# Weights loaded raw into the place of their low halves, without a ring, and new orders for rows 1 and 2

## The edit

Each chunk of weights is loaded straight into the part of its weight tensor where its low half will stand; the high half is written to its own part, and the low half over the raw data. The ring, and with it every wait of a load for a split, is gone. SyncE issues all 11 chunks of wkd, wkv and wq one after the other behind the AdaLN weights. The 8 chunks of wo are issued by ScalarE, in its own queue, in three places of its program, after the last AdaLN product. Splits of GpSimd's two chunks go to VectorE. The kv chunk comes after five q chunks. ScalarE's, VectorE's and SyncE's orders for rows 0 to 2 are rewritten, and one more step of ScalarE and VectorE is written out by hand; the loops are as before.

```diff
+        with ExitStack() as early:
+            wq_raw = early.enter_context(nc.sbuf_tensor("wq_raw", [P, PARTS, KC, C], F32))
         wq = sb("wq", [P, PARTS, KC, C], F32R)
...
-        CHUNKS = ([("kd", k) for k in range(0, KC, per)] + [("kv", 0)] + [("q", k) for k in range(KC)]
-                  + [("o", k) for k in range(KC)])
-        POOLS = [("o", 1), ("o", 3)]
+        CHUNKS = ([("kd", k) for k in range(0, KC, per)] + [("q", k) for k in range(5)] + [("kv", 0)]
+                  + [("q", k) for k in range(5, KC)] + [("o", k) for k in range(KC)])
...
             def load_chunk(n):
                 kind, k = CHUNKS[n]
-                if n >= RING:
-                    sp.wait_ge(*split_done(CHUNKS[n - RING]))
...
-                sp.dma_start(ring[:, ring_slot(CHUNKS[n]), :], src).then_inc(chunk_loaded[n % RING], 16)
+                sp.dma_start(raw_of(CHUNKS[n]), src).then_inc(chunk_loaded[n], 16)
...
-            load_chunks(0, 4)
+            load_chunks(0, 10)
+            spread_x(1)
             sp.wait_ge(mod_ready, 2)
             sp.dma_start(mod_dram, mod_all[:, :, :]).then_inc(mod_stored, 16)
-            load_chunk(5)
-            spread_x(1)
-            load_chunks(6, 8)
             load_x(2)
-            load_chunk(9)
             spread_ckv(0)
-            load_chunks(10, 11)
             load_mod(2)
-            load_chunk(12)
             spread_k(0)
-            load_chunks(13, 15)
             spread_q(0, 0)
             spread_ckv(1)
             spread_x(2)
-            load_chunks(16, 17)
             load_x(3)
             spread_q(0, 1)
-            load_chunk(18)
...
+            def load_out_weights(first, last):
+                act.wait_ge(ada_done, ADA)
+                for n in range(first, last + 1):
+                    act.dma_start(raw_of(CHUNKS[n]), w_o[CHUNKS[n][1], :, :]).then_inc(chunk_loaded[n], 16)
...
-            split_chunks_hi(2, 6)
+            split_chunks_hi(2, 7)
+            load_out_weights(11, 12)
             modulate_lower(1)
-            split_chunks_hi(7, 8)
+            load_out_weights(13, 14)
+            split_chunks_hi(8, 9)
             split_ckvt_hi(0)
-            split_chunks_hi(9, 10)
+            split_chunks_hi(10, 11)
+            load_out_weights(15, 18)
             copy_v(0, 0)
...
             split_qt_hi(1, 0)
+            split_ckvt_hi(2)
             split_y_hi(0, 0)
+            exps(1, 0)
+            split_qt_hi(1, 1)
+            exps(1, 1)
+            exps(1, 2)
+            split_y_hi(0, 1)
+            exps(1, 3)
+            modulate_lower(3)
+            split_kt_hi(2)
+            copy_v(2, 0)
+            split_qt_hi(2, 0)
+            split_y_hi(1, 0)
...
-            for i in range(4, 6):
-                slot(i, i % 2)
+            slot(5, 1)
...
             square_ckv(2)
             split_kt_lo(1)
+            square_q(1, 1)
+            square_p(0, 1)
             split_chunk_lo(17)
             split_chunk_lo(18)
             normalise(3)
-            square_q(1, 1)
-            square_p(0, 1)
             square_x(3)
+            maxima(1, 0)
+            split_y_lo(0, 0)
             row_stats(4)
             halves_counted(4)
-            maxima(1, 0)
+            maxima(1, 1)
             aggregate(4)
-            split_y_lo(0, 0)
+            invert(1, 0)
+            maxima(1, 2)
+            turn_k(2)
+            maxima(1, 3)
+            normalise(4)
+            square_p(1, 0)
+            split_y_lo(0, 1)
...
-            for i in range(2, 4):
-                slot(i)
+            slot(3)
```

More of the change, by code:

```diff
@@ L17 @@
 LN_EPS = 1e-5
-RING = 5
 SQ = 32
@@ L51, in adaln_gqa_attention @@
             ada_w = early.enter_context(nc.sbuf_tensor("ada_w", [P, ADA, C], F32))
+        with ExitStack() as early:
+            wo_raw = early.enter_context(nc.sbuf_tensor("wo_raw", [P, PARTS, KC, C], F32))
         wo = sb("wo", [P, PARTS, KC, C], F32R)
+        with ExitStack() as early:
+            wkd_raw = early.enter_context(nc.sbuf_tensor("wkd_raw", [P, PARTS, KC, LATENT], F32))
         wkd = sb("wkd", [P, PARTS, KC, LATENT], F32R)
+        with ExitStack() as early:
+            wkv_raw = early.enter_context(nc.sbuf_tensor("wkv_raw", [P, PARTS, KL, 2 * LATENT], F32))
         wkv = sb("wkv", [P, PARTS, KL, 2 * LATENT], F32R)
@@ L88, in adaln_gqa_attention @@
         inv_sums = sb("inv_sums", [P, KV * PER_KV])
-        with ExitStack() as early:
-            ring = early.enter_context(nc.sbuf_tensor("ring", [P, RING, C], F32))
         pa = sb("pa", [P, 2, PER_KV, P])
@@ L122, in adaln_gqa_attention @@
         ada_loaded = sems("ada_loaded", KC)
-        chunk_loaded = sems("chunk_loaded", RING)
+        chunk_loaded = sems("chunk_loaded", 2 * KC + 3)
         ident_zero = sem("ident_zero")
@@ L134, in adaln_gqa_attention @@
         lo_split = sem("lo_split")
-        pool_split = sem("pool_split")
         x_loaded = sem("x_loaded")
@@ L191, in adaln_gqa_attention, with place_of, raw_of, half_of @@
         per = C // LATENT
-        CHUNKS = ([("kd", k) for k in range(0, KC, per)] + [("kv", 0)] + [("q", k) for k in range(KC)]
-                  + [("o", k) for k in range(KC)])
-        POOLS = [("o", 1), ("o", 3)]
-        LOWS = [c for c in CHUNKS if c not in POOLS]
+        CHUNKS = ([("kd", k) for k in range(0, KC, per)] + [("q", k) for k in range(5)] + [("kv", 0)]
+                  + [("q", k) for k in range(5, KC)] + [("o", k) for k in range(KC)])
         def split_done(chunk):
[L198 to L208, removed]
+            return lo_split, CHUNKS.index(chunk) + 1
+        def place_of(chunk, tensors, part):
             kind, k = chunk
             if kind == "kd":
-                return lambda part: wkd[:, part, k:k + per, :].rearrange("p k n -> p (k n)")
+                return tensors[kind][:, part, k:k + per, :].rearrange("p k n -> p (k n)")
             if kind == "kv":
-                return lambda part: wkv[:, part, :, :].rearrange("p k n -> p (k n)")
-            weight = wq if kind == "q" else wo
-            return lambda part: weight[:, part, k, :]
+                return tensors[kind][:, part, :, :].rearrange("p k n -> p (k n)")
+            return tensors[kind][:, part, k, :]
+        def raw_of(chunk):
+            return place_of(chunk, {"kd": wkd_raw, "kv": wkv_raw, "q": wq_raw, "o": wo_raw}, 1)
+        def half_of(chunk, high):
+            return place_of(chunk, {"kd": wkd, "kv": wkv, "q": wq, "o": wo}, 1 - high)
         def live(b):
@@ L300, in load_res @@
                         sp.wait_ge(out_stored, 32 * b)
-                    else:
-                        sp.wait_ge(*split_done(("o", KC - 1)))
                     sp.dma_start(res[:, :], x[bass.ds(b, 1), :, :].rearrange("a t c -> (a t) c")).then_inc(res_loaded, 16)
@@ L315, in load_chunk @@
                 kind, k = CHUNKS[n]
-                if n >= RING:
-                    sp.wait_ge(*split_done(CHUNKS[n - RING]))
-                src = {"kd": lambda: w_kd[k // per, :, :], "kv": lambda: w_kv,
-                       "q": lambda: w_q[k, :, :], "o": lambda: w_o[k, :, :]}[kind]()
-                sp.dma_start(ring[:, ring_slot(CHUNKS[n]), :], src).then_inc(chunk_loaded[n % RING], 16)
+                src = {"kd": lambda: w_kd[k // per, :, :], "kv": lambda: w_kv, "q": lambda: w_q[k, :, :]}[kind]()
+                sp.dma_start(raw_of(CHUNKS[n]), src).then_inc(chunk_loaded[n], 16)
             def load_chunks(first, last):
@@ L491, in out_product @@
                     if not again(b) and n == 0 and half == 0:
-                        pe.wait_ge(*split_done(POOLS[-1]))
-                        pe.wait_ge(*split_done(LOWS[-1]))
+                        pe.wait_ge(*split_done(CHUNKS[-1]))
                     if half == 0:
@@ L562, in split_hi @@
             def split_hi(chunk):
[L563 to L566, removed]
+                act.wait_ge(chunk_loaded[CHUNKS.index(chunk)], 16)
+                act.activation(half_of(chunk, 1), raw_of(chunk), ACT.Copy).then_inc(hi_split, 1)
+            def load_out_weights(first, last):
+                act.wait_ge(ada_done, ADA)
+                for n in range(first, last + 1):
+                    act.dma_start(raw_of(CHUNKS[n]), w_o[CHUNKS[n][1], :, :]).then_inc(chunk_loaded[n], 16)
             def modulate_lower(b):
@@ L622, in exps @@
                         act.wait_ge(pv_done[p], 2 * b)
-                    else:
-                        act.wait_ge(*split_done(CHUNKS[3 * RING - 1 + p]))
                     for r in range(4):
@@ L637, in split_y_hi @@
                         act.wait_ge(out_done[1], b)
-                    else:
-                        act.wait_ge(*split_done(CHUNKS[3 * RING + 1]))
                     act.activation(yt[:, 0, p, :, :].rearrange("p j (i b) -> p i j b", b=SQ),
@@ L652, in _ @@
                            ).then_inc(h_lower_hi, 1)
-            split_chunks_hi(2, 6)
+            split_chunks_hi(2, 7)
+            load_out_weights(11, 12)
```

(71 more changed lines are left out.)

## What the kernel has to compute

```python
proj = t_emb @ W_ada.T + b_ada                       # one modulation per row
scale, shift = proj[:, :C], proj[:, C:]
h = (x - mu) * rsqrt(var + 1e-5)
h = h * (1.0 + scale[:, None, :]) + shift[:, None, :]
q = h @ Wq.T                                         # 16 heads of 64
c_kv = h @ Wkd.T                                     # latent of 256
k = c_kv @ Wku.T; v = c_kv @ Wvu.T                   # 4 kv heads of 64
q = q * cos + rotate_half(q) * sin                   # k likewise
attn = softmax(q @ k.T / sqrt(64))                   # T = 128: the mask hides nothing
y = attn @ v
return x + y @ Wo.T
```

## The kernel as it stood

| | before |
|---|---|
| median of 3 runs | 2108.24 us (2107.18 to 2109.17) |
| profiled execution, its own time | 2106.71 us |
| its span | 2104.9 us |
| busy: TensorE / VectorE / GpSimd / ScalarE | 2046.5 / 1364.6 / 967.0 / 839.6 us |
| TensorE on the chain that ended last | 95% |
| transfer rate, first fortieth of the span / mean | 348 / 129 GB/s |

### Profiler output for the unedited kernel

How to read it: one execution, slowest core, us unless ns; L and a number is a source line. 1 busy time by engine, 2 the same in 40 slices (tenths; PEclk the granted TensorE clock), 3 DMA queues, 4 the chain that set the end, 5 groups by cost and what they waited for, 6 DMA issues and landing times.

```text
span 2104.9 us, 33864 instructions
## 1 busy us (share of the span) xinstructions
PE 2046.5 (97%) x10184; PEld 1633.9 (78%) x10184; DVE 1364.6 (65%) x2456; ACT 839.6 (40%) x2837; POOL 967.0 (46%) x779
## 2 busy tenths in 40 slices
PE   6779999999999999999999999999999999999998
PEld 3658888888788788788788788788788788788775
DVE  5856666666666666666666666666666666666653
ACT  2433433443443443443443343343343343343342
POOL 1634454454444444444444444445445445445432
PEclk8989999999999999999999999999999999999999
DMA  9444454454454454454454454454454454454443
GB/s 348 126 120 113 126 137 112 125 137 114 124 137 115 123 138 114 124 139 114 123 140 114 122 142 114 120 143 114 120 142 118 118 139 120 118 138 121 114 110 90
DMA packets 308323, 271.80 MB, mean 129 GB/s; under 512 B 107856, under 2 KB 271824, under 8 KB 307280
## 3 DMA queue, kind: packets, MB, share of 16 engines
q1 hardware_dynamic: 308304, 271.58, 48.7%
HBM read 86.37 MB, written 34.08 MB: 57 GB/s over the span
## 4 chain that ended last, share of the span: by engine, by line
PE 95%; DVE 2%; DMA 1%; SPq 1%; POOL 1%; issue 0%; ACT 0%; DVEq 0%; ACTq 0%; POOLq 0%
PE bank_g L398 17%; PE bank_a L398 17%; PE bank_h L398 16%; PE bank_b L398 16%; PE bank_c L398 14%; PE bank_h L486 3%; PE bank_g L486 3%; PE bank_a L470 2%; PE bank_e L470 2%; PE bank_d L470 2%; PE bank_f L470 2%; DMA ada_w<-in_w_ada 1%; SPq L241 1%; DMA xs<-in_x 0%; DMA q_raw<-qsq 0%
## 5 line engine op out<-in xcount | busy, mean ns | idle before, releaser
L1054 POOL TENSOR_TENSOR q_nat<-q_nat,turned 128x512 f32<-128x512 f32 x128 | 206.8, 1616 | 635.5 <-DVE turned L773 635.5
L398 PE MATMUL bank_g<-wo,yt 128*128 128x512 f32 x1536 | 379.6, 396 | 0.0
L398 PE MATMUL bank_h<-wo,yt 128*128 128x512 f32 x1536 | 372.4, 391 | 0.0
L398 PEld LDWEIGHTS bank_g<-wo,yt 128*128 128x128 f32 x1536 | 283.9, 188 | 110.4 <-issue 51.9
L398 PE MATMUL bank_b<-wq,ht 128*128 128x512 f32 x1536 | 361.9, 390 | 3.6 <-DVE turned L773 3.6
L398 PE MATMUL bank_a<-wq,ht 128*128 128x512 f32 x1536 | 360.3, 389 | 4.6 <-DVE wq L885 2.8
L398 PEld LDWEIGHTS bank_a<-wq,ht 128*128 128x128 f32 x1536 | 288.5, 188 | 66.4 <-DVE wq L885 3.7
L398 PEld LDWEIGHTS bank_b<-wq,ht 128*128 128x128 f32 x1536 | 284.2, 188 | 60.7 <-issue 4.0
L398 PEld LDWEIGHTS bank_h<-wo,yt 128*128 128x128 f32 x1536 | 284.3, 188 | 59.4 <-issue 1.6
L614 ACT ACTIVATE qt<-q_raw 128x512 fp32r<-128x512 f32 x128 | 144.6, 1130 | 443.0 <-DMA q_raw<-qsq 443.0
L398 PEld LDWEIGHTS bank_c<-wkd,ht 128*128 128x128 f32 x1536 | 191.2, 194 | 59.6 <-issue 49.5
(11 more groups left out here) (102 smaller groups left out, 2924.7 us busy)
## 6 DMA issues: line engine op xcount, KB each, us to landing
xs<-in_x SPq DMA_DIRECT2D x64, 512.0 KB, 3.9
xt<-xsq SPq DMA_DIRECT2D x256, 128.0 KB, 2.8
q_raw<-qsq SPq DMA_DIRECT2D x512, 64.0 KB, 2.1
pa<-psq SPq DMA_DIRECT2D x256, 128.0 KB, 2.6
pb<-psq SPq DMA_DIRECT2D x256, 128.0 KB, 2.7
res<-in_x SPq DMA_DIRECT2D x64, 512.0 KB, 3.5
out_y<-res SPq DMA_DIRECT2D x128, 256.0 KB, 2.8
ada_w<-in_w_ada SPq DMA_DIRECT2D x8, 1024.0 KB, 11.6
```

The source lines that it names most:

```text
L398: mm = pe.matmul(bank_ap, stationary(s, k), moving(m, k), start=(k == n_k[0] and (s, m) == PASSES[0]), stop=(k == n_k[1] and (s, m) == PAS ...
L1054: pool.tensor_tensor(q_nat[:, :], q_nat[:, :], turned[:, :], ALU.add).then_inc(q_added[n], 1)
```

## Forecast, written ahead of the run

TensorE was taken to bound the kernel, so only its entry into the steady loops, at the first output product, could move. Gains of 3 + 2 + 11 = 16 us, less 2 us, gave 14 us: 2094 us, range 2086 to 2103.

## On the chip

Run time went down by 0.51%.

| | before | after |
|---|---|---|
| median of 5 runs | 2107.78 us (2105.86 to 2109.17) | 2096.88 us (2095.79 to 2098.01) |
| ratio to before, 95% interval | | 0.9949 [0.9934, 0.9963] |
| profiled execution, its own time / span | 2106.71 / 2104.9 us | 2098.01 / 2096.2 us |
| first output product starts | 124.62 us | 114.26 us |
| from there to the end of the span | 1980.3 us | 1981.9 us |

The change made the kernel 10.9 us faster by the medians. The last row is the first thing to read: everything behind the first output product takes the same time to within 1.6 us (1980.3 to 1981.9 us in the traces of all eight kernels of this study), so the gain lies ahead of it, where TensorE comes 10.36 us sooner.

The account below looks back on a forecast made before the run.

Parts of the forecast that it names:

- TensorE bounds the steady loop, so only its entry can move: From row 3 on TensorE never idles; only its first output product's start, 124.62 us, can move.
- The main cause: row 4's x no longer holds up row 1's softmax: Before kv_product(2): the 14.82 us wait goes once ckv split and maximum move ahead; start near 106 us.
- the three moves that the prediction counted here: ckv split ahead of exps(1, 0), maximum ahead of row_stats(4), row 1's second-half q squares earlier; together about 11 us.
- About 11 us: Stretch from row 2's kv product to the first output product, forecast to start near 113 instead of 124.62 us.
- About 3 us: q chunks before the first scores: the ring's waits, 1.72 and 1.1 us, go when chunks are issued at once.
- perhaps 2 us: First scores: part of their 3.56 us wait goes as q_raw no longer queues behind three output-weight chunks.
- 2 us taken off: VectorE, nearly full, takes over two splits from GpSimd, 1.2 us each; a deduction from the 16 us sum.
- 3 us net: Early gains before row 1's stretch: 3 us for q chunks plus 2 us for first scores, less 2 us.
- the list of waits: Four long TensorE waits before the first output product: 1.72 and 1.1 us (ring), 3.56 us (scores), 14.82 us (kv_product(2)).
- one pair of scores: The scores ahead of the first output product, counted at 2.7 us with a cold clock.
- The way to the other side: Second-queue loads delay small spreads, row 2's probabilities come late, holes reopen: about 2113 us; chance of slower 0.05.

Follow-up runs that it names:

- all eight kernels of this study: The kernel before (2107.78 us), the changed kernel (2096.88 us) and six follow-up variants of one or the other, measured from 2097.21 to 2108.35 us.
- the same 23 runs: 23 more runs of the unchanged kernel before, median 2107.07 us, against which the first four follow-up experiments were set.

## Review

### Why the prediction was right, and which of its terms were too large

**TensorE bounds the steady loop, so only its entry can move.** Right. TensorE is busy for 32.00 of 32 us of the loop before and after, and all traces take 1980.3 to 1981.9 us from the first output product to the end. That product starts at 124.62 us before and 114.26 us after.

**The main cause: row 4's x no longer holds up row 1's softmax.** Right, and it is what made the kernel faster. Before, VectorE's first maximum of row 1 stood behind the statistics of row 4, whose x landed at 113.97 us; the exponentials waited for it, and behind them in ScalarE's order stood both the ckv split and the split of row 1's second q half that TensorE needed next. With only that maximum (and the low half of y) moved ahead of the statistics, the old kernel took 2100.57 us instead of 2107.07 us: 6.5 us of the 10.2 by which the changed kernel (2096.88 us) is faster than the same 23 runs. With all the new order and the old ring it took 2098.78 us. With the new loads and the old order it took 2105.30 us, and TensorE's wait was back at 15.86 us. With only the ckv split moved, the wait named in the profile fell from 14.82 to 0.71 us and the time stayed (2108.35 us): both splits hung on the same maximum. Of the three moves that the prediction counted here, the ckv split ahead, the maximum ahead and the squares of q ahead, the maximum carries the gain: from the start of the pv product of row 0 (probabilities times v) to that of the first output product TensorE took 21.83 us before, 14.05 us with the maximum alone and 14.22 us with all three.

**"About 11 us" for that stretch.** Too large: 8.7 us (10.36 us less the 1.68 us by which TensorE was ahead at its start), and 7.6 us with the order alone. The step that failed is that q of row 1's second half, landing near 106.5 us, is split near 109 us, as if ScalarE were free for it. In the kernel after it landed near 104.5 us, even ahead of that, but ScalarE split it only at 107.55 us, because it stands behind the exponentials of row 1, and these waited until 106.17 us for a maximum that VectorE reached after two weight splits (2.85 us), a normalise and a transpose. That is 3 us of the 6.13 us that TensorE waits there. The two halves of the split itself took 1.12 us on ScalarE and 1.51 us on GpSimd, about the 2.5 us that the step had allowed from landing to done; the wait was missing. The same question, what stands ahead on the engine and what does that wait for, had been asked of the ckv split and not of the split next to it.

**"About 3 us" for the q chunks and "perhaps 2 us" for the first scores, 2 us taken off.** 3 us net were expected. At the pv product of row 0 1.7 us of lead were left (1.8 us in time by the run with the new loads and the old order). Both effects came. The q stalls shrank from 1.72 and 1.11 us to 0.86 us. The q that the first scores wait for landed at 69.97 us instead of 72.28 us, no longer behind three output-weight chunks, and the wait of 3.56 us before these scores is gone. (It is not all the transfer's: with the ring and the same order up to there it was 0.64 to 2.12 us in the three traces in which the q product ahead of it ran slower.) When TensorE began the next q product it was 3.80 us ahead. What the two splits that VectorE took over cost was not measured apart.

The step that failed is the list of waits: it named four, and left out 2.81 us before the q product of row 1 (for VectorE) and 1.98 us before the ckv product of row 2 (for GpSimd's low half of h). At the second the kernel after waits 3.13 us. VectorE's copy of the high half came 3.75 us sooner (83.73 and 87.48 us), but GpSimd took up the low half only 2.45 us sooner (85.81 and 88.26 us): the inverse deviation of row 3 and a part of the probabilities, which it runs ahead of it, ended at 85.84 us (86.81 us before) and now held it up. The lead fell there from 3.80 to 2.46 us, and to 1.68 us by the pv product.

Ahead of that, the ring's wait was exchanged for others. The spreads of row 1's x had landed in 3.0 us (median) behind the ring's loads; behind 11 chunks and beside two loads of the second queue they took 6.1 us, 8.7 us at most, and VectorE and ScalarE got that x at 48.78 us. Then VectorE's work for row 2 stood ahead of turning k, and TensorE waited 2.21 us for the copy of v. Lifting either alone made the kernel no faster: with the normalising of row 2 moved back, the ckv product of row 1 came 2.06 us sooner and the next q product 0.30 us (2097.21 us in all); with the two loads moved back, x came 3.15 us sooner and the ckv split 1.71 us later (2098.48 us).

The Trainium skill, page "DMA: Bandwidth & Descriptors", section "Issuing engines are not separate DMA queues", says that transfers started by different engines run on the same 16 DMA engines and interleave, so that a second issuing engine saves only the issue time. The traces agree: x landed 3.15 us sooner when two 512 KB loads of the other queue were out of its way.

**TensorE's clock, which the prediction counted only for one pair of scores.** It took on one side and gave on the other. After the waits of 2.21 and 1.82 us the q product of row 1 ran 7.31 us instead of 5.69 us, at a granted clock of 0.79 in 67 to 75 us. The scores and the kv product behind it then ran 0.88, 0.88 and 1.55 us instead of 1.65, 1.48 and 2.76 us, where the kernel before was granted 0.57 (76 to 83 us). The run with the loads alone paid on neither side (5.73, then 0.98, 0.88 and 1.66 us), after a wait of 3.04 us.

**How far one trace carries.** The four kernels with the ring run the same program up to about 98 us, and their pv product of row 0 starts at 102.79, 102.36, 102.17 and 103.92 us. That spread of 1.75 us is as large as the early lead of 1.68 us. The two kernels with the new loads and this same early order start it at 101.11 and 100.01 us, so the lead is there, but its size is known only roughly (1.8 us in time, interval 0.4 to 4.2 us).

**The way to the other side**, the second queue's loads holding up the small spreads so much that holes reopen after the first output product, did not come: the spreads were held up, but in the kernel after TensorE waits for nothing from that product to 2030 us.

**The sum.** 14 us were forecast (2094 us), 10.9 us measured (2096.88 us), inside 2086 to 2103 us. 11 us of it were 8.7 us, and 3 us net were 1.7 us.

### What to carry to other kernels

The engine named beside a wait says what came last, not what the wait is worth. Before pricing the removal, follow each input of the next few products back through its engine's order, and ask of each what stands ahead of it and what that waits for; here two inputs hung on one maximum, and moving the one named brought nothing. Work that waits for a late transfer belongs behind work that others wait for. And a load that is no longer held back by a ring still shares the transfer engines: here the small transfers beside them took 6.1 us instead of 3.0 us.

### What the runs showed of the hardware that was not expected

The granted TensorE clock differs between traces at the same place, and not in step with the length of the waits ahead of it. Busy time by engine in windows, first the kernel after, then the kernel before; the number behind POOL's is the granted clock, where 1.00 is 2.4 GHz and 0.50 is 1.2 GHz, and one between them is a mean over the window:

```profile
61.00:67.00 6.00, 4.60 (x24) 4.36 (x24) 4.98 (x8) 1.77 (x3) 3.03 (x3) 0.72 0.11 23
67.00:75.00 8.00, 7.44 (x27) 6.03 (x28) 7.79 (x9) 4.08 (x5) 5.12 (x3) 0.79 0.51 110
75.00:83.00 8.00, 8.00 (x41) 6.62 (x40) 5.78 (x13) 5.59 (x22) 3.32 (x3) 1.00 0.37 110
```

```profile
61.00:67.00 6.00, 2.63 (x20) 2.25 (x19) 5.51 (x11) 1.81 (x3) 2.79 (x3) 1.00 0.41 124
67.00:76.00 9.00, 5.49 (x24) 4.19 (x23) 7.92 (x8) 4.74 (x6) 6.88 (x4) 0.95 0.91 255
76.00:83.00 7.00, 6.95 (x24) 6.09 (x25) 7.00 (x12) 3.17 (x13) 3.52 (x3) 0.57 0.85 280
110.00:118.00 8.00, 0.00 (x0) 0.00 (x0) 3.46 (x7) 1.99 (x10) 0.10 (x1) 0.50 0.80 239
```

Before, the clock stood at full speed through 61 to 67 us with 2.63 us of work in 6 us, and was low only later, in 76 to 83 us, although TensorE was then busy for 6.95 of 7 us; after, it was at 0.72 in 61 to 67 us with 4.60 us of work.

The four kernels with the ring show it best, as they run the same program here. Behind the same wait of 2.81 or 2.82 us the q product of row 1 took 5.69 us (the kernel before), 8.48 us (only the order new), 7.13 us (only the ckv split moved) and 7.31 us (only the maximum moved). Where it took 5.69 us, the scores and the kv product behind it took 1.65, 1.48 and 2.76 us; where it took 8.48 us, they took 0.98, 0.88 and 1.55 us. So the same waits can be paid for in one trace by the product right behind them and in another by products further on, and a duration of one trace is not yet the kernel's. What decides between the two is not shown here.

The Trainium skill, page "TensorE: Matmul & The Clock Gate", section "What's actually happening", says that the throttled clock is the default and activity lifts it. The traces agree: before, it was 0.50 through 110 to 118 us, in which TensorE did nothing, and it is 1.00 in the steady loop, where TensorE is busy for 32.00 of 32 us.
